# Eight turns of the slot order in place of two, in a sparse graph convolution

**Profile.** The page is one execution under the profiler, slowest core; times in us unless marked ns, Lnnn a source line. Parts: engine busy times, 40 slices in busy tenths (PEclk is TensorE's granted clock), DMA queues, the critical chain, the costliest instruction groups (busy, mean ns, idle before and its releaser), DMA issues.

```text
span 296.2 us, 3391 instructions; the slowest of 8 cores (284.1 to 296.2 us)
## 1 busy us (share of the span) xinstructions
PE 147.3 (50%) x875; PEld 98.9 (33%) x875; DVE 152.5 (52%) x283; ACT 139.9 (47%) x262; POOL 83.1 (28%) x104
## 2 busy tenths in 40 slices
PE   0153153647357454456737538764476425155940
PEld 0010010102113111144726538764475415045620
DVE  0131341558284869459676647744357433455451
ACT  1760564737465684143553443534347435534431
POOL 8000000000000008744362534573345441320012
PEclk9997555776857758555598597778957756555596
DMA  7999999999999937999999999999999999997202
GB/s 228 302 292 306 302 333 356 337 328 351 334 352 329 354 128 256 286 331 344 336 344 337 342 341 340 343 337 316 334 334 338 345 340 338 332 346 282 86 3 72
DMA packets 16344, 89.08 MB, mean 301 GB/s; under 512 B 2884, under 2 KB 5188, under 8 KB 6264
## 3 DMA queue, kind: packets, MB, share of 16 engines
q0 software_dynamic: 8784, 54.07, 53.8%
q1 hardware_dynamic: 7536, 34.74, 35.2%
HBM read 98.63 MB, written 0.52 MB: 335 GB/s over the span
## 4 chain that ended last, share of the span: by engine, by line
DMA 53%; issue 13%; PE 12%; SPq 9%; DVE 8%; POOL 2%; ACT 1%; DVEq 1%; POOLq 0%; ACTq 0%
DMA ring<-rest,row_at 33%; DMA ring<-own_t 19%; SPq L311 7%; PE ps_out L865 6%; PE ps_out L818 4%; DVE parts L621 2%; SPq L320 2%; DVE t_store L526 2%; PE ps_idx L860 1%; ACT junk L445 1%; POOL dinv L401 1%; POOL ring L394 1%; DVE base L569 0%; DVE base L573 0%; ACT ring L455 0%
## 5 line engine op out<-in xcount | busy, mean ns | idle before, releaser
L394 POOL DMA_INDIRECT ring<-rest,row_at x60 | 62.1, 1035 | 176.6 <-issue 114.7
L455 ACT ACTIVATE ring<-ring 128x1088 f32<-128x1088 f32 x60 | 66.5, 1109 | 69.2 <-DMA ring<-rest,row_at 66.8
L621 DVE TENSOR_REDUCE parts<-ring 128x1 f32<-128x960 f32 x60 | 68.3, 1149 | 40.4 <-DMA ring<-rest,row_at 31.4
L445 ACT ACTIVATE junk<-ring 128x1024 bf16<-128x1024 f32 x56 | 58.7, 1049 | 43.7 <-DMA ring<-own_t 43.7
L865 PE MATMUL ps_out<-support,t_store 128*128 128x128 f32 x240 | 51.1, 401 | 24.1 <-DVE support L638 24.1
L865 PEld LDWEIGHTS ps_out<-support,t_store 128*128 128x128 f32 x240 | 48.6, 309 | 26.4 <-issue 26.4
L818 PE MATMUL ps_out<-ring,hot 128*32 128x512 f32 x224 | 45.7, 959 | 0.1
L798 PE MATMUL ps_rank<-marks,before 128*128 128x4 bf16 x14 | 2.3, 164 | 51.5 <-DVE marks L491 51.3
L491 DVE TENSOR_SCALAR marks<-col_abs 128x4 bf16<-128x4 f32 x14 | 2.4, 169 | 47.1 <-ACT junk L445 47.1
L798 PEld LDWEIGHTS ps_rank<-marks,before 128*128 128x128 bf16 x14 | 1.4, 100 | 67.6 <-issue 67.6
L879 PE MATMUL ps_sup<-w_t_sb,x_t 128*128 128x128 f32 x30 | 9.3, 403 | 26.8 <-ACT x_t L462 26.8
(11 more groups left out here) (97 smaller groups left out, 131.7 us busy)
## 6 DMA issues: line engine op xcount, KB each, us to landing
ring<-own_t SPq DMA_DIRECT2D x28, 1024.0 KB, 28.8
own_block<-own_cols SPq DMA_DIRECT2D x4, 1024.0 KB, 30.9
ring<-rest,row_at POOLq DMA_INDIRECT x60
base<-x_own SPq DMA_DIRECT2D x1, 512.0 KB, 23.3
out<-base SPq DMA_DIRECT2D x4, 128.0 KB, 1.9
w_t_sb<-w_t SPq DMA_DIRECT2D x1, 64.0 KB, 16.3
bias<-b SPq DMA_DIRECT2D x1, 64.0 KB, 16.9
t_store<-own_t,row_at POOLq DMA_INDIRECT x1
```

Source lines behind the costliest of these rows:

```text
L394: nc.gpsimd.indirect_dma_start(out=a_load(g, h), out_offset=None, in_=rest[h], in_offset=bass.IndirectOffsetOnAxis(ap=row_at[:, g:g + 1], ...
L445: nc.scalar.activation(junk[:, k % 2], c_tile(k), ACT.Abs, accum_out=col_abs[:, k:k + 1])\
L455: nc.scalar.activation(share, share, ACT.Copy, accum_out=parts[:, g, H + h:H + h + 1])\
L621: nc.vector.tensor_reduce(parts[:, g, h:h + 1], a_part(g, h)[:, 0:V_COLS], AX_X, ALU.add)\
```

**Starting point.**

| what | before |
| --- | --- |
| median of 3 runs | 299.62 us (295.79 to 300.66) |
| profiled execution, its own time | 297.91 us |
| its span on the slowest core (core 1) | 296.2 us |
| spans of the 8 cores | 284.1 to 296.2 us |
| busy share PE, DVE, ACT, POOL | 50%, 52%, 47%, 28% |
| DMA, mean | 301 GB/s, 89.08 MB |
| of that the gathers' queue (q0) | 54.07 MB, 53.8% of 16 engines' span |

**Reference program.**

```python
def _L0_gnn_ref(x, adjacency, W, b):
    a_hat = adjacency + jnp.eye(adjacency.shape[0], dtype=adjacency.dtype)
    dinv = jnp.sum(a_hat, axis=1) ** (-0.5)
    a_norm = dinv[:, None] * a_hat * dinv[None, :]
    support = x @ W.T + b
    return a_norm @ support
x = _layernorm(x + _L0_gnn_ref(x, adj, L0_gnn_W, L0_gnn_b), axis=-1)
```

**Change tried.**

`SUM_AT` with its two masks goes, and `TURNS` = 8 comes. Before, even pieces put rank a + 8b in slot 4a + b (a from 0 to 7, b from 0 to 3) in even tiles, and the same with a turned by four in odd tiles; odd pieces ran a in reverse. Now piece w turns a by 3w modulo 8, so that eight orders follow each other over the pieces, and odd tiles stay four ahead. `tile_slot` holds two sequences of double length, and `make_hot` reads 32 slots of each from a start that depends on the piece, through a four-dimensional view. `slot_mask` gets eight columns, one for each turn.

```diff
--- before.py
+++ after.py
@@ -51,7 +51,7 @@
 
 V_COLS = 960
 RING = 11
-SUM_AT = ((31, 47), (3, 51))
+TURNS = SLOTS // 4
 CT = 8
 CHUNKS = TILES // CT
 EXTRA_AT = 10
@@ -97,9 +97,9 @@
         before = sb("before", [P, P], BF16)
         ones = sb("ones", [P, P], BF16)
         one = sb("one", [P, 1])
-        tile_slot = sb("tile_slot", [P, 2, WT, SLOTS])
+        tile_slot = sb("tile_slot", [P, 2, 2 * SLOTS])
         over_slot = sb("over_slot", [P, P])
-        slot_mask = sb("slot_mask", [P, 2])
+        slot_mask = sb("slot_mask", [P, TURNS])
         row_no = sb("row_no", [P, TILES])
         row_low = sb("row_low", [P, TILES])
         row_batch = sb("row_batch", [P, TILES])
@@ -282,6 +282,9 @@
         def a_landed(g, h):
             return a_in[(g * H + h) % RING], ((g * H + h) // RING + 1) * 16
 
+        def turn(w):
+            return 3 * w % TURNS
+
         def place(w):
             return w if w < OVER_AT else w + 1
 
@@ -341,13 +344,13 @@
             nc.gpsimd.affine_select(out=ident[:], in_=ident[:], compare_op=ALU.not_equal, fill=1.0, base=0,
                                     pattern=[[-1, P]], channel_multiplier=1).then_inc(const_set, 1)
 
-            nc.gpsimd.iota(tile_slot[:, 0, 0::2], pattern=[[0, 2], [1, 8], [8, 4]], base=0, channel_multiplier=0,
+            nc.gpsimd.iota(tile_slot[:, 0, 0:SLOTS], pattern=[[1, TURNS], [8, 4]], base=0, channel_multiplier=0,
                            allow_small_or_imprecise_dtypes=True).then_inc(const_set, 1)
-            nc.gpsimd.iota(tile_slot[:, 0, 1::2], pattern=[[0, 2], [-4, 2], [1, 4], [8, 4]], base=4, channel_multiplier=0,
+            nc.gpsimd.iota(tile_slot[:, 0, SLOTS:], pattern=[[1, TURNS], [8, 4]], base=0, channel_multiplier=0,
                            allow_small_or_imprecise_dtypes=True).then_inc(const_set, 1)
-            nc.gpsimd.iota(tile_slot[:, 1, 0::2], pattern=[[0, 2], [-1, 8], [8, 4]], base=7, channel_multiplier=0,
+            nc.gpsimd.iota(tile_slot[:, 1, 0:SLOTS], pattern=[[-4, 2], [1, 4], [8, 4]], base=4, channel_multiplier=0,
                            allow_small_or_imprecise_dtypes=True).then_inc(const_set, 1)
-            nc.gpsimd.iota(tile_slot[:, 1, 1::2], pattern=[[0, 2], [4, 2], [-1, 4], [8, 4]], base=3, channel_multiplier=0,
+            nc.gpsimd.iota(tile_slot[:, 1, SLOTS:], pattern=[[-4, 2], [1, 4], [8, 4]], base=4, channel_multiplier=0,
                            allow_small_or_imprecise_dtypes=True).then_inc(const_set, 1)
             nc.gpsimd.iota(row_no[:], pattern=[[B * P, BATCHES], [1, B]], base=-REST, channel_multiplier=B,
                            allow_small_or_imprecise_dtypes=True).then_inc(const_set, 1)
@@ -504,8 +507,11 @@
                 if w >= 2:
                     dve.wait_ge(selected, w - 1)
                 dve.wait_ge(cap_ready, w + 1)
-                nc.vector.tensor_tensor(hot[:, w % 2], tile_slot[:, w % 2],
-                                        rank_cap[:].unsqueeze(2).to_broadcast([P, WT, SLOTS]), ALU.is_equal)\
+                at = slice(4 * turn(w), 4 * turn(w) + SLOTS)
+                nc.vector.tensor_tensor(hot[:, w % 2].rearrange("p (a b) s -> p a b s", b=2),
+                                        tile_slot[:, :, at].unsqueeze(1).to_broadcast([P, WT // 2, 2, SLOTS]),
+                                        rank_cap[:].rearrange("p (a b) -> p a b", b=2).unsqueeze(3)
+                                        .to_broadcast([P, WT // 2, 2, SLOTS]), ALU.is_equal)\
                   .then_inc(hot_ready, 1)
 
             def keep_rows(w):
@@ -515,7 +521,7 @@
 
             def keep_pack(w):
                 dve.wait_ge(selected, w + 1)
-                nc.vector.tensor_scalar(t_store[:, place(w)], ps_pack[w % 2], slot_mask[:, w % 2:w % 2 + 1], None, ALU.mult)\
+                nc.vector.tensor_scalar(t_store[:, place(w)], ps_pack[w % 2], slot_mask[:, turn(w):turn(w) + 1], None, ALU.mult)\
                   .then_inc(packed, 1)
                 add_own(added(w), ps_pack[w % 2])
 
@@ -698,12 +704,14 @@
 
             dve.wait_ge(const_set, CONSTS)
             columns = ident[:].rearrange("p (h c) -> p h c", h=2)
-            for k, (first, second) in enumerate(SUM_AT):
+            for k in range(TURNS):
+
+                first, second = 4 * (TURNS - 1 - k) + 3, SLOTS + 4 * ((TURNS + 3 - k) % TURNS) + 3
                 nc.vector.tensor_reduce(slot_mask[:, k:k + 1], columns[:, :, first:second + 1:second - first],
                                         mybir.AxisListType.XY, ALU.add).then_inc(mask_set, 1)
-            dve.wait_ge(mask_set, 2)
+            dve.wait_ge(mask_set, TURNS)
             nc.vector.tensor_scalar(slot_mask[:], slot_mask[:], -1.0, 1.0, ALU.mult, ALU.add).then_inc(mask_set, 1)
-            dve.wait_ge(mask_set, 3)
+            dve.wait_ge(mask_set, TURNS + 1)
             for w in range(W):
                 mark(w)
                 if w >= 1:
```

**Predicted.** The gathers were taken to bound the kernel to its end, in a drain of late engines. One to two rows less there, 1.5 to 3 us, with small added work, gave 297.3 us, range 293.5 to 300.3 us.

**Effect.** The changed kernel takes 296.06 us (median of 20 runs, 294.5 to 298.12) against 299.29 us for the kernel before (median of 20 runs, 295.79 to 300.82). That is 3.2 us less.

A forecast was written before the change was run, and what follows sets the result against it.

The forecast's parts named there:

- the end is a drain of a few late engines: End of core 1's gathers: DMA share falls to 0.58, 0.19, then 0.03 as a few of 16 engines finish late.
- the added work is free: Slot matrix stays at 293 ns per piece; six more mask reductions of 153 ns run at 7 us, before the first matrix.
- if an engine serves neighbouring partitions: Gathers: the old mirror gave engines ranks 24/25 and 30/31, or 26/27 and 28/29, differing by roughly 1.7 rows of 100.
- The forecast of the sign: Gathers' load per engine: eight turns should halve a difference of roughly 1.7 rows of 100, so the kernel gets faster.
- one to two rows less on the latest engine of the slowest core: End of the gathers: 1 to 2 rows less on that engine, saving 1.5 to 3 us.
- 1.6 us for each row: Gathers: time a row of 33 KB costs its DMA engine, at 21.2 GB/s for each engine.
- the 9 us that an even load was said to give back at most: Core 1's drain up to 283 us: mean idle time of the engines, 0.42 x 5 + 0.81 x 5 + about 2.8.
- The way to slower: Gathers: full ranks pile on one engine of a core near the end, two rows more, 302.5 us; slower by over 2%: 0.05.

**Why the prediction was right, and where it was off.**

The prediction was 297.3 us with a range of 293.5 to 300.3, faster by less than 2%. The measured 296.06 us lies inside, 1.2 us below the centre. The path was right; the layout, the number of rows and the price of a row were not, and these errors partly made up for each other.

**The main cause.** The change took rows off the fullest DMA engine of the slowest core. Counted on the inputs, with each of the 16 engines serving four partitions and the four that lie 32 further on, core 1's fullest engine held 107 gathered rows before and holds 104 after, at a mean of 101.1. Core 1's median span fell from 297.4 to 293.1 us, and in the two profiled executions the mean idle time of its engines between 270 us and the last landing fell from 9.0 to 4.7 us. With the two old orders written back into the new code, and nothing else undone, the kernel took 299.39 us, 0.9998 of the time before, and core 1 was the slowest again in every run. So the order alone made the gain.

The packet records of core 1's traces bear the count out. Before, from 278.94 us on, the last packets of 8 KB follow one another without overlap until the landing at 283.02 us: one engine works alone, by the count the one with 107 rows, where the next three have 104. With the eight turns taken one by one (turn w for piece w), two engines work on alone from 276.3 us, one of them to the last landing at 281.45 us; counted, they hold 105 and 106 rows, and the next 103.

**Right: the end is a drain of a few late engines.** The last gather of core 1 was issued at 258.76 us and landed at 283.02 us, while the DMA share fell to 0.58, 0.19 and 0.03. The same 54.07 MB moved before and after, at 338 and 339 GB/s while all engines were full.

**Right: the added work is free.** The slot matrix takes 293 ns for each piece before and after; the eight mask reductions run from 6.8 to 7.2 us, ahead of the first matrix at 13.7 us. The new code with the old orders took 0.9998 of the time before.

**Wrong in form: "if an engine serves neighbouring partitions".** A piece of 128 partitions is four tiles of 32 slots, and the high ranks are the ones that can be empty. The prediction paired neighbouring ranks (24 with 25, 30 with 31), as if an engine had eight partitions in a row. Counted that way, the change would have raised the fullest engine of all cores from 110 to 113 rows, and by the prediction's own price the time with it. With one order for all pieces, reversed in every odd tile, which under that rule puts 117 rows on one engine, the kernel took 297.65 us and not some 308. With the last two tiles of each piece reversed in place of the odd ones it took 302.81 us. Together they fit an engine that writes four neighbouring partitions and the four that lie 32 further on, that is the same slots of the first two tiles of a piece, or of the last two. The Trainium skill, page "DMA: Bandwidth & Descriptors", section "The descriptor swizzle", states this layout for a 128-partition transfer issued from GpSimd: engine 0 takes partitions 0 to 3 and 32 to 35, engine 8 takes 64 to 67 and 96 to 99. This case's runs, with indirect gathers, agree: 297.65 against 302.81 us for two kernels that differ only in which tiles are reversed. The forecast of the sign survived by luck: the old orders gave an engine ranks 24, 27, 28 and 31 or else 25, 26, 29 and 30 over the pieces, two classes whose fill happens to differ by as much as in the wrong pairing (1.7 rows, estimated from a chance of 0.22 for a row to be marked).

**Mis-sized: one to two rows less on the latest engine of the slowest core, 1.5 to 3 us.** It was three rows, and 4.3 us of that core's median span. The evenness that eight turns bring on the average is only part of it. The same eight turns taken one by one over the pieces left 106 rows there, core 1 at 295.8 us and the kernel at 297.51 us; the change's sequence, turn 3w modulo 8 for piece w, happens to suit this data better. The excess was cut off at the top, since core 3 kept its 106 rows and nearly its span (293.9 before, 293.4 after) and now shares the last place. That is why the kernel gained 3.2 us by the medians (2.6 by the ratio of 0.9912) and not 4.3.

**Mis-sized: 1.6 us for each row.** That was the price while all 16 engines were busy. In the drain it is lower. The timeline of core 1 before, at its last two degree sums (start, us), each released by a landing:

```profile
280.64 1.15 DVE L621 TENSOR_REDUCE parts<-ring 128x1 f32<-128x960 f32 x1 [2.87 <-DMA ring<-rest,row_at]
...
283.11 1.15 DVE L621 TENSOR_REDUCE parts<-ring 128x1 f32<-128x960 f32 x1 [1.31 <-DMA ring<-rest,row_at]
```

and after:

```profile
277.92 1.15 DVE L627 TENSOR_REDUCE parts<-ring 128x1 f32<-128x960 f32 x1 [1.00 <-DMA ring<-rest,row_at]
280.07 1.15 DVE L627 TENSOR_REDUCE parts<-ring 128x1 f32<-128x960 f32 x1 [0.99 <-DMA ring<-rest,row_at]
```

The landings lie 2.47 us apart before and 2.15 us after. That is eight and seven packets of 8 KB at 0.31 us each: counted by the layout above, the last engine has no empty slot in the last group before and one after, and the packet records show as many. Four parts of a row then cost 1.24 us, and three rows 3.7 us of the 4.3 by which the median span fell; the rest is not explained. For the same reason the 9 us that an even load was said to give back at most is too high: the 1.64 MB that moved after 270 us would take 4.85 us of the 13.02 at 338 GB/s, which leaves an estimated 8.2 us.

**The way to slower did not come.** The prediction gave two rows more on one engine of a core already near the end, and 302.5 us. Core 0 did get such an engine (102 to 104 rows, median span 289.6 to 290.8 us), but before it stood 7.8 us below core 1, and after it is still 2.6 us below core 3.

**What to carry to other kernels.**

A DMA stage that shows a share of 1.00 can still end in a drain: look at the last stretches, where the share falls while one transfer is awaited, and count the load of each of the 16 engines by the partitions it serves, not the load of the queue. Where some partitions of a gather stay empty, spread the empty ones over the engines by that layout and count the result on the data, core by core, since one engine of one core sets the time. And ask which core is next: a gain on the slowest core ends where the next one stands, here 3.5 us below.

**What was not expected of the hardware.**

The speed of one DMA engine was not constant. With all engines busy it moved 21 GB/s (338 GB/s over 16). In the drain it moved 26.5 GB/s (237 GB/s at a share of 0.56, in the run with the last two tiles reversed), so some imbalance is made good by itself. On core 1 before, the median packet of 8 KB took 309 ns while all engines were busy (125 to 180 us), as most did in the drain; but the mean was 379 ns, and a quarter took over 400 ns.

The same fullest engine can go with another span. With one order for all pieces core 1 has 107 rows on its fullest engine and a median span of 295.5 us; with the two old orders it has 107 rows as well, and 297.4 us. The four lightest engines hold 92 to 95 rows in the first case and 97 or 98 in the second, which would fit; that this is the reason was not tried by itself.
